# Norming, projecting and storing batch 0 apart from the other batches

**Profile.** How to read it: one execution, slowest core, us unless ns; L and a number is a source line. 1 busy time by engine, 2 the same in 40 slices (tenths; PEclk the granted TensorE clock), 3 DMA queues, 4 the chain that set the end, 5 groups by cost and what they waited for, 6 DMA issues and landing times. The chain is left out here.

```text
span 188.4 us, 3182 instructions
## 1 busy us (share of the span) xinstructions
PE 160.7 (85%) x1105; PEld 112.1 (59%) x1105; DVE 118.0 (63%) x371; ACT 69.6 (37%) x182; POOL 57.6 (31%) x93
## 2 busy tenths in 40 slices
PE   7999449789999998998789999898998958999920
PEld 2688339279889895774235544466874535776520
DVE  2157769268679796536454377468574698745474
ACT  2452022114453445532546233575435303552130
POOL 6055194065655763415300027400005030000030
PEclk9999955578999999999799999999999999999995
DMA  6990002754650000273000000000000000000002
GB/s 159 360 356 20 0 0 56 174 128 109 137 129 0 5 2 3 60 203 143 3 0 0 0 0 0 5 0 0 2 0 0 3 0 0 0 0 3 0 0 56
DMA packets 6505, 9.97 MB, mean 53 GB/s; under 512 B 2767, under 2 KB 5016, under 8 KB 6106
## 3 DMA queue, kind: packets, MB, share of 16 engines
q1 hardware_dynamic: 6080, 9.29, 17.3%
q10 hardware_dynamic: 410, 0.48, 1.0%
HBM read 8.46 MB, written 1.31 MB: 52 GB/s over the span
## 5 line engine op out<-in xcount | busy, mean ns | idle before, releaser
L457 PE MATMUL bank<-onesb 128*128 128x512 bf16 x141 | 38.8, 423 | 1.0 <-DVE onesb L1131 1.0
L416 POOL TENSOR_TENSOR half_mem<-identb,nm 128x256 bf16<-128x256 bf16 x32 | 19.5, 615 | 20.0 <-DVE nm L1202 19.8
L457 PEld LDWEIGHTS bank<-onesb 128*128 128x128 bf16 x141 | 14.3, 107 | 17.0 <-issue 4.4
L1202 DVE TENSOR_REDUCE nm<-bank 128x2 bf16<-128x352 f32 x32 | 16.4, 517 | 9.3 <-PE bank L573 9.0
L969 ACT ACTIVATE mid_mem<-mid_mem 128x352 f32<-128x352 f32 x20 | 9.9, 497 | 22.1 <-DVE mid_mem L1213 22.1
L571 PE MATMUL bank<-stack_mem 72*128 72x176 bf16 x64 | 13.3, 250 | 1.7 <-DMA stack_mem<-q_parts 1.4
L591 PE MATMUL bank<-stack_mem 72*128 72x176 bf16 x64 | 14.2, 247 | 0.0
L597 PE MATMUL bank<-half_mem,onesb 128*128 128x176 bf16 x64 | 14.0, 246 | 0.0
L573 PE MATMUL bank<-half_mem,identb 128*128 128x176 bf16 x64 | 13.2, 248 | 0.0
L448 POOL TENSOR_TENSOR mid_mem<-mid_mem,bias_mem 128x256 f32<-128x256 f32 x2 | 1.6, 818 | 28.8 <-DVE mid_mem L1531 28.8
L1213 DVE TENSOR_TENSOR mid_mem<-bank,bias_mem 128x352 f32<-128x352 f32 x20 | 10.2, 514 | 0.1
(11 more groups left out here) (273 smaller groups left out, 363.4 us busy)
## 6 DMA issues: line engine op xcount, KB each, us to landing
bias_mem<-bias_q SPq DMA_DIRECT2D x1, 1408.0 KB, 9.0
bias_mem<-bias_k SPq DMA_DIRECT2D x1, 1408.0 KB, 13.5
stack_mem<-q_parts SPq DMA_DIRECT2D x11, 96.0 KB
mid_mem<-w SPq DMA_DIRECT2D x1, 1024.0 KB, 7.6
stack_mem<-k_parts SPq DMA_DIRECT2D x10, 96.0 KB
mid_mem<-w2b SPq DMA_DIRECT2D x1, 512.0 KB, 8.3
q_parts<-half_mem SPq DMA_DIRECT2D x4, 96.0 KB, 2.8
WAs<-wa SPq DMA_DIRECT2D x1, 382.1 KB
```

Of the source, the lines that this page charges most:

```text
L416: pool.tensor_tensor(diag1[:, b % 2, h, :].rearrange("p (q k) -> p q k", q=TB), identb[:, :].unsqueeze(1).to_broadcast([P, TB, P]), nm1[:, ...
L457: pe.matmul(idle[:, :].rearrange("p (k q) -> p k q", k=4), onesb[:, :], onesb[:, :].unsqueeze(1).to_broadcast([P, 4, P]), start=True, stop ...
L1202: dve.tensor_reduce(nm1[:, n // NH, n % NH, :], bank[n % 2][:, 0:TB * SPAN].rearrange("p (q k) -> p q k", q=TB), AX.X, ALU.max, negate=Tru ...
```

**Timings so far.**

| what | value |
|---|---|
| time, median of 3 runs | 191.92 us (189.65 to 192.26) |
| profiled execution, its time | 190.32 us |
| profiled execution, its span | 188.4 us, mean granted TensorE clock 0.933 |
| busy: PE, DVE, ACT, POOL | 160.7, 118.0, 69.6, 57.6 us |
| chain that ended last, share of the span | PE 24%, DVE 11%, ACT 6%, POOL 3% |
| store of 96 KB to `q_parts`, issue to landing | 2.8 us |

**Task.**

```python
x = L0_conv(x, ...)                    # x + softmax(q k^T / 8) v wo + bo, dense, per batch of 256 tokens
x = x + L1_conv(_gn(x), ...)           # neighbourhood attention, 8 heads, 7 x 7 window
t = _to_tokens(x)
t = t + L2_attn(_ln_t(t))              # softmax(t t^T / 8) t
t = t + L2_ffn(_ln_t(t), ...)          # 8 experts, top 2 of a batch, with a layer norm inside
t = t + L3_attn(_ln_t(t), ...)         # gated attention
t = t + L3_ffn(_ln_t(t), ...)          # 8 experts with a capacity, top 1 of a token

def _gn(v, G=32, eps=1e-05):           # mean and variance of 2 channels x 256 positions
    g = v.reshape(B_, H_, W_, G, C_ // G)
    m = jnp.mean(g, axis=(1, 2, 4), keepdims=True)
    s = jnp.var(g, axis=(1, 2, 4), keepdims=True)
    return ((g - m) / jnp.sqrt(s + eps)).reshape(v.shape)
```

**Patch.** Batch 0's transposed `X1` is taken right after its update, and its statistics, scale, norm, projection and parts run between the steps of the first attention on the other batches; batches 1 to 3 are normed together behind it (`pair`, `group_variance` and `group_scale` are called for two groups). The first attention's transposed probabilities are copied by ScalarE and no longer by VectorE. ScalarE takes the high part straight from PSUM. Queries and keys of one part are rows of one DRAM tensor, so a batch has two stores where it had three. ScalarE issues three of batch 0's loads ahead of the norms of batches 1 and 3. Twelve `keep_warm` matmuls are new. In every layer norm the offset of the variance, and the negated mean where ScalarE norms, are made by VectorE behind the aggregate and no longer by GpSimd.

```diff
+WARM = {"update": 2, "group": 4, "scale": 6, "start": 9, "weights": 2, "stacks": 8, ...
-        q_parts = nc.dram_tensor("q_parts", (B, 3, C, N), BF16, kind="Internal").ap()
-        k_parts = nc.dram_tensor("k_parts", (B, 5, C, N), BF16, kind="Internal").ap()
+        qk_parts = nc.dram_tensor("qk_parts", (B, 5, 2 * C, N), BF16, kind="Internal").ap()
+        QK_BANK = (4, 6, 5, 4)
+        def store_parts(queue, b, parts, at):
+            queue.wait_ge(sem("qk_part"), 2 * b + parts - 1)
+            queue.dma_start(qk_parts[b, at:at + parts].rearrange("i r n -> r i n"), part[:, 0:parts, b * N:b * N + N]) \
                 .then_inc(sem(f"parts_stored{b}"), 16)
-            store_repeated(sp, 0)
-            store_queries(sp, 0)
+            store_parts(sp, 0, 2, 3)
+            store_parts(sp, 0, 3, 0)
             load_stack(sp, 0, [("keys", 1), ("queries", 0), ("queries", 1)])
@@ gpsimd @@
+            group_scale(0, slice(0, 1), gn_g[:, 2:3])          # pow, then times the negated mean
             pool.tensor_copy(bias_part[:, 0, :, :], biasK[:, some_heads, :]).then_inc(sem("bias_part"), 1)
+            pool.wait_ge(sem("qk_part"), 2)
             pool.wait_ge(sem("bias_part"), 1)
             pool.tensor_tensor(bias_rest[:, :, :], biasK[:, some_heads, :], bias_part[:, 0, :, :], ALU.subtract) \
                 .then_inc(sem("bias_part"), 1)
-            pool.wait_ge(sem("gn_step"), 2)
-            pool.tensor_tensor(gn_r[:, :], gn_v[:, :], mhalf[0:C, 0:B], ALU.pow).then_inc(sem("gn_rstd"), 1)
+            group_scale(1, slice(1, B), gn_g[:, 2 * B + 1:3 * B])
...
-                pool.wait_ge(sem("ln_mv"), n + 1)
-                pool.tensor_scalar(ln_ve[s][:, t], ln_mv[s][:, t, 1], LN_EPS, None, ALU.add) \
-                    .then_inc(sem("ln_ve"), 1)
-                if on_act:
-                    pool.tensor_scalar(ln_nm[s][:, t], ln_mv[s][:, t, 0], -1.0, None, ALU.mult) ...
@@ tensor: the loop over batches, the four transposes and one pair become @@
+            scores0(0)
+            values0()
+            turn_p0(0)
+            scores0(1)
+            attend0(0)
+            scores0(2)
+            turn_x1(0)
+            turn_p0(1)
+            scores0(3)
+            pair(0, 0, 1)
+            turn_p0(2)
+            attend0(1)
+            attend0(2)
+            project(0)
+            turn_p0(3)
+            turn_x1(1)
+            turn_x1(2)
+            attend0(3)
+            keep_warm(WARM["update"], bank[7])
+            turn_x1(3)
+            keep_warm(WARM["group"], bank[7])
+            pair(1, 1, 3)
+            keep_warm(WARM["scale"], bank[7])
+            project(1)
+            project(2)
+            project(3)
@@ scalar @@
+            exp0(0)
+            act.wait_ge(sem("vx_p"), 1)
+            act.activation(VX[:, :, 0:C], bank[7][:, :].rearrange("p (t c) -> p t c", t=T), ACT.Copy) \
+                .then_inc(sem("vx"), 1)
+            turned_p0(0)
+            exp0(1)
+            exp0(2)
+            turned_p0(1)
+            turned_p0(2)
+            normed0(0)
+            exp0(3)
+            high_part(0)
+            turned_p0(3)
+            load_stack(act, 0, [("keys", 0), ("keys", 2), ("queries", 2)])
+            normed0(1)
+            normed0(3)
             for b in range(1, B):
+                high_part(b)
@@ vector @@
+            maximum0(0)
+            maximum0(1)
+            update0(0)
+            maximum0(2)
+            dve.wait_ge(sem("vector_step"), group_stats(0))
+            then(dve.bn_aggr(gn_e[0:C, 0, :], gn_st[:, 0, :]))
+            dve.scalar_tensor_tensor(out=gn_e[0:C, 0, 1:2], in0=gn_e[0:C, 0, 0:1], scalar=gn_e[0:C, 0, 0:1],
+                                     in1=gn_e[0:C, 0, 1:2], op0=ALU.mult, op1=ALU.add).then_inc(sem("gn_e"), 1)
+            group_variance(0, 0, 1)
+            maximum0(3)
+            update0(1)
+            update0(2)
+            group_stats(1)
+            lower_parts(0)
+            group_stats(2)
+            update0(3)
+            dve.wait_ge(sem("vector_step"), group_stats(3))
...
+            group_variance(1, 1, B - 1)
+            dve.wait_ge(sem("gn_nb"), 2)
+            dve.tensor_scalar(XN1[0:C, 2 * N:3 * N], bank[2][0:C, 0:N], gn_r[:, 2:3], gn_nb[:, 2:3],
+                              ALU.mult, ALU.add).then_inc(sem("xn1_v"), 1)
+            for b in range(1, B):
+                lower_parts(b)
...
+                dve.tensor_scalar(ln_ve[s][:, t], ln_mv[s][:, t, 1], LN_EPS, None, ALU.add).then_inc(sem("ln_ve"), 1)
+                if (s, k) in ON_ACT:
+                    dve.tensor_scalar(ln_nm[s][:, t], ln_mv[s][:, t, 0], -1.0, None, ALU.mult) \
+                        .then_inc(sem("ln_nm"), 1)
```

More of the change, by code:

```diff
@@ L28 @@
 MASKED = -1e30
-WARM = {"start": 9, "weights": 2, "stacks": 8, "b_norm": 12, "logits": 2, "loads": 4, "routing": 10,
+WARM = {"update": 2, "group": 4, "scale": 6, "start": 9, "weights": 2, "stacks": 8, "b_norm": 12, "logits": 2, "loads": 4, "routing": 10,
         "selection": 11, "c_norm": 34, "c_steps": {1: 1, 2: 3, 3: 3}, "a_steps": {3: 4},
@@ L287, in hybrid_kernel @@
         o_t = out.rearrange("b (q p) c -> b p q c", p=P)
-        def store(queue, b, target, source, parts):
-            queue.wait_ge(sem("qk_part"), 3 * b + parts)
-            queue.dma_start(target.rearrange("i r n -> r i n"), source[:, 0:parts, b * N:b * N + N]) \
+        def store_parts(queue, b, parts, at):
+            queue.wait_ge(sem("qk_part"), 2 * b + parts - 1)
+            queue.dma_start(qk_parts[b, at:at + parts].rearrange("i r n -> r i n"), part[:, 0:parts, b * N:b * N + N]) \
                 .then_inc(sem(f"parts_stored{b}"), 16)
[L296 to L303, removed]
         def load_stack(queue, b, pieces):
-            queue.wait_ge(sem(f"parts_stored{b}"), 3 * 16)
+            queue.wait_ge(sem(f"parts_stored{b}"), 2 * 16)
             for kind, piece in pieces:
[L309 to L316, removed]
+                side, stack = (0, QS) if kind == "queries" else (1, KSt)
+                first = 0 if kind == "queries" else piece
+                stack = stack[3 * HD * piece:3 * HD * piece + 3 * HD]
+                rows = qk_parts[b, first:first + 3].rearrange("i (d s h) n -> s (i d) (h n)", d=HD, s=2)[side]
+                queue.dma_start(stack[:, b, :, :].rearrange("r h n -> r (h n)"), rows) \
                     .then_inc(sem(f"stack_landed{b}"), 16)
@@ L364, in _, with group_scale @@
             pool.tensor_copy(biasQb[:, :, :], biasQ[:, :, :]).then_inc(sem("pool_const"), 1)
+            def group_scale(group, columns, negated_mean):
+                pool.wait_ge(sem("gn_v"), group + 1)
+                pool.tensor_tensor(gn_r[:, columns], gn_v[:, columns], mhalf[0:C, columns], ALU.pow) \
+                    .then_inc(sem("gn_rstd"), 1)
+                pool.wait_ge(sem("gn_rstd"), group + 1)
+                pool.tensor_tensor(gn_nb[:, columns], negated_mean, gn_r[:, columns], ALU.mult).then_inc(sem("gn_nb"), 1)
+            group_scale(0, slice(0, 1), gn_g[:, 2:3])
             pool.wait_ge(sem("biasK_landed"), 16)
-            pool.wait_ge(sem("pool_const"), 7)
+            pool.wait_ge(sem("pool_const"), 9)
             some_heads = slice(PE_HEADS[0], NH, PE_HEADS[1] - PE_HEADS[0])
             pool.tensor_copy(bias_part[:, 0, :, :], biasK[:, some_heads, :]).then_inc(sem("bias_part"), 1)
+            pool.wait_ge(sem("qk_part"), 2)
             pool.wait_ge(sem("bias_part"), 1)
@@ L495, in _ @@
                     .then_inc(sem("g0_p"), 1)
[L497 to L533, removed]
@@ L536, in _, with scores0, values0 @@
-            for b in range(B):
+            def scores0(b):
+                pe.wait_ge(sem("g0"), b + 1)
+                if b >= 2:
+                    pe.wait_ge(sem("exp0"), 2 * (b - 1))
+                scores(b, G0, XT).then_inc(sem("s0"), 1)
+            def values0():
+                pe.wait_ge(sem("wvo_s"), 1)
+                for t in range(T):
+                    last = pe.matmul(bank[7][:, t * C:t * C + C], XT[:, t * P:t * P + P], Wvo[:, :],
+                                     start=True, stop=True)
+                last.then_inc(sem("vx_p"), 1)
@@ new lines, in turn_p0, with attend0 @@
+            def turn_p0(b):
+                pe.wait_ge(sem("exp0"), 2 * b + 2)
+                if b == 0:
+                    pe.wait_ge(sem("cst_landed"), 16)
+                if b == 1:
+                    pe.wait_ge(sem("vx"), 1)
+                if b >= 2:
+                    pe.wait_ge(sem("pt0"), b - 1)
+                transpose_p(b).then_inc(sem("pt0_p"), 1)
+            def attend0(b):
+                pe.wait_ge(sem("pt0"), b + 1)
+                if b == 0:
+                    pe.wait_ge(sem("pool_const"), 1)
+                    pe.wait_ge(sem("vx"), 1)
+                if b < 2:
+                    pe.wait_ge(sem("g0"), b + 3)
+                else:
+                    pe.wait_ge(sem("x1"), b - 1)
+                for q in range(TB):
```

(164 more changed lines are left out.)

64 lines of the change are left out of this document (25 added, 39 removed).

**After the run.** Run time went down by 3.8%.

The kernel after took 183.26 us (median of 10 runs) where the kernel before took 190.32 us (10 runs in the same sets): a ratio of 0.9616, 95% interval 0.9556 to 0.9675, so 3.8% faster. The ratio is that of the fast executions alone, so it is not quite the quotient of the two medians. The profiled execution of the kernel after was a quick one: 181.3 us, span 179.5 us, mean granted clock 0.987, where six of its twelve recorded executions showed 0.967 to 0.970 and about 183 us.

The account below looks back on a forecast made before the run. The prediction took batch 0's stack loads to gate the neighbourhood attention before, and TensorE after. From 191.9 us it took 4.1 for the earlier start and 0.9 for the layer norms, giving 186.9 us, range 184.2 to 190.2.

Parts of the forecast that it names:

- Loads no longer gate the attention: Before the neighbourhood attention: batch 0 starts from its own update, so its stacks land near 30.5 us and stop holding the start.
- one start at 33.8 us, between two clocks: First score matmul of the neighbourhood attention: forecast at 33.8 us instead of 37.94, 4.1 us earlier.
- TensorE as the next gate: Before the first attention head: TensorE's projections, values and eight fillers hold the start, to 36.9 us at half clock, about 32 if full.
- Layer norms, 0.9 us: Later layer norms: variance offset moves from GpSimd (0.24 us) to VectorE; four such norms on the path save 0.9 us.
- The feared side: ScalarE's batch 0 loads before norms 1 and 3: late stores hold projections to 30 us, total 194; slower given 0.07.
- The starting point: Whole kernel: the time before the change, taken as 191.9 us, from which the forecast savings were subtracted.

**Why the prediction was right in direction and too small.**

The main cause of the measured 3.8% is that batch 0's stacks land about ten us sooner (their loads end near 27.8 us, where the first head had waited for them to 37.94). With its stores held back to their old place and all else of the change kept, the kernel took 190.08 us, ratio 0.9998 (0.9960 to 1.0036) to the kernel before. What it brings depends on TensorE's clock: with the twelve new filler matmuls left out the kernel took 187.35 us (0.9769), and with them 183.26 us (0.9616). Fillers in the kernel before, without the early landing, brought 189.11 us (0.9880).

- **Loads no longer gate the attention: right.** Landing was forecast for 30.5 us (the forecast's own terms add up to 30.1); it was 27.8. Batch 0's update ended at 13.7 and not at the 15.3 of the kernel before, since the new order attends to batch 0 earlier; the two stores, issued from 20.78, had landed by 23.52, and the six loads took 4.3 us instead of the 5.5 counted.
- **The failing step: one start at 33.8 us, between two clocks.** The forecast had both ends right: TensorE's queue ends near 36.9 at half clock and near 32 at full clock. The first score matmul came at 36.15 without the new fillers (granted clock 0.50 to 0.55 from 24 to 32 us) and 31.59 with them (1.00 throughout). The forecast then took 33.8, which belongs to neither level, so the term came to 4.1 us where the two profiles show 6.35. In the two executions with and without the new fillers TensorE was busy 2.99 and 1.72 of the 4 us from 20 to 24, and the clock fell in the second alone. The Trainium skill ("TensorE: Matmul & The Clock Gate", section "What's actually happening") says that the clock has two states, 1.2 and 2.4 GHz, and that activity lifts it from the lower; the trace agrees, with 0.50 and 1.00 as the levels that stay. A start near 33.8 does occur, when the clock falls on the way: with the layer norms' small instructions put back on GpSimd, and all the same up to there, one execution lost its clock near 29 us and started at 34.16. It took 185.85 us at a mean clock of 0.949, and two of the twelve executions of the kernel after are like it in time and mean clock (185.14 and 185.08 us, 0.949 and 0.952). So the sum should have been worked out for each case, with a chance for each.
- **A term left out: the first heads.** In the kernel before, the clock also fell at 40.3 us, with the first heads running, and stood at 0.50 to 43.7. In the kernel after it stayed at 1.00 there, and another 1.15 us came free between the first head and the first layer norm (60.45 - 37.94 against 52.95 - 31.59). The view of busy time by stretch had shown that dip before the change.
- **TensorE as the next gate: wrong at full clock.** With the eight fillers ahead of the first head left out, the first score matmul came at 30.10 us and not 31.59, but the first maximum at 32.30 against 32.26, and the time was 183.79 us. VectorE, which ends its parts at 32.35, holds the attention there. The forecast had that end right, at "near 33", and put it second. In the execution that lost its clock near 29 us TensorE was the gate: VectorE waited 2.73 us for it, and the first maximum came at 34.99.
- **Layer norms, 0.9 us: a gain, but smaller.** The instruction left GpSimd (0.24 us). From the first aggregate of the third norm VectorE's half of the fourth comes after 8.87 us where it came after 8.90, since VectorE now does the next half's work later. But ScalarE's half comes 0.26 us sooner, and with it the fifth norm. From the first norm to the second another 0.13 us are gained. From the first norm to the fifth it is 79.14 us with the instructions on VectorE and 79.71 to 79.88 with them on GpSimd, in five traces that each have one fall of the clock there; so the move brings about 0.6 to 0.7 us, an estimate. With these instructions put back the kernel took 183.58 us, too near to 183.26 to tell.
- **The feared side did not come.** ScalarE issued batch 0's loads at 23.52 and was back long before the scale for batches 1 and 3, which came at 26.1; the stores were never late enough to hold it.
- **The starting point.** 191.9 us was a median of three runs; over ten it is 190.32. That is 1.6 of the 3.6 us by which 186.9 missed. In ratios the forecast was 0.974 and the measurement 0.9616.

About 1.8 us of the 8.9 that the two profiles show is not in the medians. The profiled execution of the kernel after had a mean clock of 0.987 and six of the others 0.967 to 0.970; which stretch loses its clock in those is not shown. Traces of its variants point at two short falls that the profiled execution does not have. With one behind the second layer norm, 25.03 us pass from the second norm to the third (without the twelve new fillers, and with the stores held back), where it is 24.36 without a fall. With one more between the fifth norm and the end, that stretch takes 48.6 to 48.8 us and not 48.1. Together they would make about 1.3 us, an estimate. So of the 1.0 us by which the profile of the kernel after gains between the second norm and the third, about 0.7 is that fall and not the change.

**What to carry to other kernels.**

Work that makes a later stage's first input is worth pulling ahead of the pipeline that it ends, if a store and a load lie between: 2.7 us to store and 4.3 us to load passed here under work that was there anyway. The Trainium skill ("DMA: Bandwidth & Descriptors", section "Rules for kernel authors") gives this as issuing a DMA early and waiting on it late; in this trace the wait before the first head, 1.36 us beside eight fillers of 3.62 us, went away. Then look at what stands in the engines' own queues ahead of that first use, at the clock that they will have there: the change without its new fillers gave 2.3%, and with TensorE's waits filled 3.8%. Where a clock has two levels, forecast each level, and a fall on the way, with a chance for each; a figure in between hides which case is meant.

**What the runs showed of the hardware.**

The clock fell while TensorE was fully busy, some time after its last wait, and not in every execution of the same instructions. Busy time by stretch of the kernel after without the eight fillers ahead of the first head: TensorE was busy all of 28 to 30 us, and lost its clock in that stretch.

```profile
28.00:30.00 2.00, 2.00 (x18) 1.97 (x17) 1.93 (x4) 0.70 (x2) 1.89 (x4) 0.92 0.00 0
30.00:32.00 2.00, 1.48 (x10) 1.14 (x9) 1.86 (x7) 0.60 (x1) 1.84 (x3) 0.50 0.57 164
```

The kernel after, with the same instructions on TensorE up to there and the same wait of 1.02 us before its projections:

```profile
28.00:30.00 2.00, 2.00 (x19) 1.94 (x18) 1.93 (x4) 0.67 (x2) 1.88 (x4) 1.00 0.00 0
30.00:32.00 2.00, 2.00 (x15) 1.09 (x13) 1.86 (x7) 0.60 (x1) 1.83 (x4) 1.00 0.59 164
```

The kernel after with the layer norms' small instructions back on GpSimd, which has the same wait of 1.02 us and the same instructions up to there, lost its clock in the same stretch, with the eight fillers in place:

```profile
28.00:30.00 2.00, 2.00 (x14) 1.97 (x13) 1.93 (x4) 0.58 (x2) 1.88 (x4) 0.68 0.00 0
```

The kernel before with fillers added (four ahead of its group matmul, ten behind it, 26 for eight ahead of the first head) did it too: its TensorE was filled from 22.13 to 24.46 us, waited 1.26 us, then worked without a break, and its clock was at 0.59 from 28.8 to 33.0 us. Whether the earlier wait brought the fall on is not shown. What is shown is that one profiled execution does not tell which clock the median has.
